# A one-core graph layer: the late sort in steps of four columns, two steps between VectorE and ScalarE redistributed

## The diff under test

60 columns are sorted on chip instead of 58, so 110 are scattered. After step 7 VectorE makes the one-hot matrices of two steps (four columns) in each instruction; the rings grow from 7 to 8 and from 2 to 4 places. In the hidden stage ScalarE scales the outward part out of PSUM (`hid_scale`), and ScalarE's `relu` goes: a very negative number is added to rows with no edge, and the rectifier is a maximum in the VectorE instruction that adds to x.

```diff
-PCOLS = 58
+PCOLS = 60
-RS, VT, VD = 7, 4, 3
+RS, RO, VT, VD = 8, 4, 4, 3
...
+            def sort_two(n):
+                shape = [TP, 2, VD, CH, 2]
+                o, r = n % RO, n % RS
+                dve.wait_ge(sort_hot, n - RO + 2)
+                dve.wait_ge(sort_act, n - RO + 2)
+                dve.tensor_tensor(row_one[:, o:o + 2, :, :], col_2[0:TP, 0:CH, :].unsqueeze(1).to_broadcast([TP, 2, CH, 2]),
+                                  of_two(at_2[:, 0, :], n, CH), ALU.is_equal).then_inc(sort_one, 2)
+                dve.wait_ge(sort_ps, n - RS + 2)
+                dve.wait_ge(sort_one, n + 2)
+                dve.tensor_tensor(row_1h[:, r:r + 2, 0:VD, :, :], row_one[:, o:o + 2, :, :].unsqueeze(2).to_broadcast(shape),
+                                  sort_v[:, n:n + 2, :, :].unsqueeze(3).to_broadcast(shape), ALU.mult)
+                dve.tensor_tensor(chunk_1h[:, r:r + 2, :, :], col_2[0:TP, 0:NCH, :].unsqueeze(1).to_broadcast([TP, 2, NCH, 2]),
+                                  of_two(at_2[:, 1, :], n, NCH), ALU.is_equal).then_inc(sort_hot, 2)
...
-            for n in range(EARLY + 1, PCOLS // 2):
-                sort_late(n)
+            sort_places(EARLY + 1)
+            sort_parts(EARLY + 1)
+            for n in range(EARLY + 2, PCOLS // 2, 2):
+                sort_two(n)
...
-            dve.tensor_scalar(valid[:, :], rs[:, :], 0.0, None, ALU.is_gt)
+            dve.tensor_scalar(shut[:, :], rs[:, :], 0.0, -3e38, ALU.is_le, ALU.mult)
...
             def hid_var(w):
-                dve.wait_ge(hn_ps, w + 1)
-                for i in range(2):
-                    t = 2 * w + i
-                    last = dve.tensor_scalar(comb[:, w % 2, i, :], bank[0][0:TP, (2 + i) * GH:(3 + i) * GH], rinv[:, t:t + 1], None,
-                                             ALU.mult)
-                own_step(last)
+                dve.wait_ge(node_ok, w + 1)
...
-                dve.tensor_tensor(upd[:, t % 2, :], upd_at(t), bias("g2"), ALU.add).then_inc(upd_ok, 1)
+                dve.scalar_tensor_tensor(upd[:, t % 2, :], upd_at(t), shut[:, t:t + 1], bias("g2"), ALU.add,
+                                         ALU.add).then_inc(upd_ok, 1)
...
-                dve.wait_ge(relu_ok, t + 1)
-                dve.tensor_tensor(rec[:, t, :], rec[:, t, :], upd[:, t % 2, :], ALU.add).then_inc(x1_ok, 1)
+                dve.wait_ge(upd_ok, t + 1)
+                dve.scalar_tensor_tensor(rec[:, t, :], upd[:, t % 2, :], 0.0, rec[:, t, :], ALU.max,
+                                         ALU.add).then_inc(x1_ok, 1)
...
+            def hid_scale(w):
+                act.wait_ge(hn_ps, w + 1)
+                if w >= 2:
+                    act.wait_ge(hn_ok, w - 1)
+                for i in range(2):
+                    t = 2 * w + i
+                    last = act.activation(comb[:, w % 2, i, :], bank[0][0:TP, (2 + i) * GH:(3 + i) * GH], ACT.Copy,
+                                          scale=rinv[:, t:t + 1])
+                last.then_inc(node_ok, 1)
...
-            def relu(t):
-                act.wait_ge(upd_ok, t + 1)
-                act.activation(upd[:, t % 2, :], upd[:, t % 2, :], ACT.Relu, scale=valid[:, t:t + 1]).then_inc(relu_ok, 1)
...
                 if w == NW - 1:
                     both(x2_copy, 0)
+                hid_scale(w - 1)
                 hid_std(w - 1)
                 hid_copy(w)
                 if w == NW - 1:
                     hid_relu(w - 1)
-                if w >= 2:
-                    both(relu, w - 2)
                 if w < NW - 1:
                     hid_relu(w - 1)
             both(x2_copy, 1)
+            hid_scale(NW - 1)
             hid_std(NW - 1)
             hid_relu(NW - 1)
-            both(relu, NW - 2)
             both(x2_copy, 2)
-            both(relu, NW - 1)
             both(x2_copy, 3)
```

More of the change, by code:

```diff
@@ L197, in build @@
         at_2 = place("at_2", E0 + 5496, [TP, 2, PCOLS], F16)
-        sort_v = place("sort_v", E0 + 5568, [TP, VT, PCOLS], F16)
+        sort_v = place("sort_v", E0 + 5568, [TP, PCOLS // 2, VD, 2], F16)
         sort_f = place("sort_f", E0 + 5712, [TP, PCOLS])
@@ L211, in build @@
         chunk_1h = place("chunk_1h", 14816, [TP, RS, NCH, 2], F16)
-        row_one = place("row_one", 16328, [TP, 2, CH, 2], F16)
-        row_1h = place("row_1h", 16584, [TP, RS, VT, CH, 2], F16)
+        row_one = place("row_one", 16544, [TP, RO, CH, 2], F16)
+        row_1h = place("row_1h", 17056, [TP, RS, VT, CH, 2], F16)
         got = place("got", 32216, [128, NCH, RW])
@@ L273, in build @@
         rinv = sb("rinv", [TP, NT])
-        valid = sb("valid", [TP, NT])
+        shut = sb("shut", [TP, NT])
         ws_sum = sb("ws_sum", [TP, E])
@@ L378, in build @@
             sem("out_split"))
-        hidi_ok, comb_ok = sem("hidi_ok"), sem("comb_ok")
-        hid_ps, hidc_ok, hn_ps, hvar_ok, hstd_ok, hn_ok, hT_ps, hidT_ok, upd_ps, upd_ok, relu_ok, x1_ok = (
+        hidi_ok, node_ok, comb_ok = sem("hidi_ok"), sem("node_ok"), sem("comb_ok")
+        hid_ps, hidc_ok, hn_ps, hvar_ok, hstd_ok, hn_ok, hT_ps, hidT_ok, upd_ps, upd_ok, x1_ok = (
             sem("hid_ps"), sem("hidc_ok"), sem("hn_ps"), sem("hvar_ok"), sem("hstd_ok"), sem("hn_ok"), sem("hT_ps"),
-            sem("hidT_ok"), sem("upd_ps"), sem("upd_ok"), sem("relu_ok"), sem("x1_ok"))
+            sem("hidT_ok"), sem("upd_ps"), sem("upd_ok"), sem("x1_ok"))
         var2_ok, std2_ok, x2T_ps, x2T_ok, log_ps, log_ok, lexp_ok, route_ok, route_ps = (
@@ L1082, in sort_values @@
                 dve.scalar_tensor_tensor(at_2[:, 0, :], s_hi[:, P0:EC], -float(CH), slot_i[:, P0:EC], ALU.mult, ALU.add)
-                dve.tensor_copy(sort_v[:, :, :], record_h[:, P0:EC, :].rearrange("p c k -> p k c"))
+                dve.tensor_copy(sort_v[:, :, :, :], record_h[:, P0:EC, 0:VD].rearrange("p (n j) k -> p n k j", j=2))
                 own_step(dve.tensor_copy(sort_f[:, :], record_h[:, P0:EC, VD]))
@@ L1240, in sort_places @@
                     dve.wait_ge(col_ok, 1)
[L1241 to L1244, removed]
+                if n >= RO:
+                    dve.wait_ge(sort_hot, n - RO + 1)
+                    dve.wait_ge(sort_act, n - RO + 1)
+                dve.tensor_tensor(row_one[:, n % RO, :, :], col_2[0:TP, 0:CH, :], of_pair(at_2[:, 0, :], n, CH),
                                   ALU.is_equal).then_inc(sort_one, 1)
@@ L1252, in sort_parts @@
                 dve.wait_ge(sort_one, n + 1)
[L1253 to L1267, removed]
+                dve.tensor_tensor(row_1h[:, n % RS, 0:VD, :, :], row_one[:, n % RO, :, :].unsqueeze(1).to_broadcast(shape),
+                                  sort_v[:, n, :, :].unsqueeze(2).to_broadcast(shape), ALU.mult).then_inc(sort_hot, 1)
@@ new lines, in of_two @@
+            def of_two(a, n, w):
+                return a[:, 2 * n:2 * n + 4].rearrange("p (a j) -> p a j", j=2).unsqueeze(2).to_broadcast([TP, 2, w, 2])
+            def sort_two(n):
[11 more added lines that the diff above has]
+                                  of_two(at_2[:, 1, :], n, NCH), ALU.is_equal).then_inc(sort_hot, 2)
@@ L1652, in act_parts @@
                 for j in range(2):
-                    last = act.activation(row_1h[:, n % RS, VD, :, j], row_one[:, n % 2, :, j], ACT.Copy,
+                    last = act.activation(row_1h[:, n % RS, VD, :, j], row_one[:, n % RO, :, j], ACT.Copy,
                                           scale=sort_f[:, 2 * n + j:2 * n + j + 1])
```

## What the kernel has to compute

```python
exp_e = exp(weight - m)
row_sum = segment_sum(exp_e, src)
atten_e = exp_e / (row_sum[src] + 1e-06)
Mfeat = xn @ Wm + bm
out0 = segment_sum(atten_e[:, None] * Mfeat[dst], src)      # outward
out1 = segment_sum(atten_e[:, None] * Mfeat[src], dst)      # inward
h = concatenate([out0, out1], axis=-1) @ W1 + b1
h = relu(layernorm(h, gamma, beta))
h = relu(h @ W2 + b2)
h = where(row_sum > 0, h, 0.0)
x = x + h + attention(xn)
x = x + one_of_8_experts(layernorm(x)) * prob_max
```

## Where the time went without the edit

| what | value |
|---|---|
| median of 3 runs | 491.04 us (488.83 to 491.35) |
| the profiled execution's own time | 485.82 us |
| its span in the trace | 483.7 us |
| mean granted TensorE clock | 0.976 of full speed |
| busy: PE / DVE / ACT / POOL | 423.9 / 377.7 / 272.8 / 193.6 us |
| chain that ended last: PE / POOL / DVE / ACT | 37% / 31% / 9% / 6% |
| late sort on VectorE: `row_one`, `row_1h`, `chunk_1h` | 22 of each, mean 293, 560 and 377 ns |
| a scatter issue on POOL (L498) | 112, mean 1,351 ns |

### Profiler output for the unedited kernel

How to read it: one execution, slowest core, us unless ns; L and a number is a source line. 1 busy time by engine, 2 the same in 40 slices (tenths; PEclk the granted TensorE clock), 3 DMA queues, 4 the chain that set the end, 5 groups by cost and what they waited for, 6 DMA issues and landing times.

```text
span 483.7 us, 8779 instructions
## 1 busy us (share of the span) xinstructions
PE 423.9 (88%) x2725; PEld 342.2 (71%) x2725; DVE 377.7 (78%) x743; ACT 272.8 (56%) x746; POOL 193.6 (40%) x156
## 2 busy tenths in 40 slices
PE   3987999999998999987777777899898857999992
PEld 1766888888876887956555555799876746888881
DVE  6899999988877886997999998477279974555552
ACT  2878597876652222662777777554335663565550
POOL 0558878877877677780000000000000007344321
PEclk9998999999999999999999999999999958999998
DMA  7991000000000000005000000000006974233210
GB/s 214 333 261 17 3 2 3 2 4 3 1 3 3 3 3 1 3 3 192 2 1 2 1 3 1 2 0 1 0 1 247 423 241 126 85 115 119 63 65 16
DMA packets 15613, 31.05 MB, mean 64 GB/s; under 512 B 7524, under 2 KB 8155, under 8 KB 14547
## 3 DMA queue, kind: packets, MB, share of 16 engines
q1 hardware_dynamic: 9266, 23.21, 14.4%
q0 software_dynamic: 6304, 7.30, 7.6%
HBM read 24.90 MB, written 7.37 MB: 67 GB/s over the span
## 4 chain that ended last, share of the span: by engine, by line
PE 37%; POOL 31%; issue 12%; DVE 9%; ACT 6%; DMA 2%; SPq 1%; ACTq 0%; DVEq 0%; POOLq 0%
POOL slots L498 31%; PE banks L770 9%; PE banks L923 6%; PE banks L576 5%; PE banks L789 4%; ACT adj L1690 4%; PE banks L782 2%; PE banks L906 2%; PE banks L914 2%; DMA rec<-in_x 1%; DVE stat L1410 1%; PE banks L855 1%; PE banks L762 1%; DVE rec L1408 1%; PE banks L933 1%
## 5 line engine op out<-in xcount | busy, mean ns | idle before, releaser
L498 POOL DMA_INDIRECT slots<-record,row_i x112 | 151.3, 1351 | 42.0 <-issue 42.0
L509 POOL DMA_INDIRECT rec<-x_rows,get_i x17 | 18.2, 1071 | 187.3 <-DMA x_rows<-factors 182.4
L1690 ACT ACTIVATE adj<-banks x108 | 58.3, 589 | 30.2 <-PE banks L770 28.9
L770 PE MATMUL banks<-d_hot,s_hot 128*128 128x251 f16 x432 | 59.8, 276 | 2.2 <-DVE s_hot L1328 1.9
L576 PE MATMUL banks<-w_hi,xT_hi 128*125 128x512 f32 (+1 forms) x144 | 54.1, 376 | 3.0 <-ACT v_sb L1637 2.7
L576 PE MATMUL banks<-w_hi,xT_lo 128*125 128x512 f32 (+1 forms) x144 | 53.4, 371 | 0.0
L576 PE MATMUL banks<-w_lo,xT_hi 128*125 128x512 f32 (+1 forms) x144 | 53.3, 370 | 0.0
L1625 ACT ACTIVATE q_sb<-q_sb,hmax 125x64 f32<-125x64 f32 x80 | 26.7, 336 | 27.8 <-DVE hmax L1161 27.8
L770 PEld LDWEIGHTS banks<-d_hot,s_hot 128*128 128x128 f16 x432 | 33.4, 97 | 9.6 <-issue 2.5
L576 PEld LDWEIGHTS banks<-w_hi,xT_hi 128*125 128x125 f32 x144 | 27.1, 188 | 8.8 <-ACT v_sb L1637 3.0
L518 POOL DMA_INDIRECT out<-o_sb,out_i x17 | 17.1, 1006 | 39.1 <-DVE o_sb L1514 39.1
(11 more groups left out here) (312 smaller groups left out, 1080.4 us busy)
## 6 DMA issues: line engine op xcount, KB each, us to landing
w_raw<-in_w2f SPq DMA_DIRECT2D x4, 1024.0 KB, 8.8
w_raw<-in_wqkv SPq DMA_DIRECT2D x3, 1024.0 KB, 11.1
x_rows<-rec SPq DMA_DIRECT2D x10, 224.0 KB
w1a<-in_w1f SPq DMA_DIRECT2D x1, 2048.0 KB, 7.5
w1b<-in_w1f SPq DMA_DIRECT2D x1, 2048.0 KB, 16.6
b_sb<-in_b2f SPq DMA_DIRECT2D x1, 2048.0 KB, 22.2
slots<-record,row_i POOLq DMA_INDIRECT x112
rec<-in_x SPq DMA_DIRECT2D x1, 1120.0 KB
```

The source lines that it names most:

```text
L498: pool.indirect_dma_start(slots, bass.IndirectOffsetOnAxis(ap=row_i[:, c:c + 1], axis=0), record[:, c, :], None).then_inc(slot_st, 16)
L770: mm = pe.matmul(flat_banks[:, bass.ds(at_in, AW)], s_hot[:, n % DB, i, q, :, j], d_hot[:, n % DB, q, :, j], start=False, stop=(i == WT - ...
L1690: act.activation(adj[:, bass.ds(w, BW2)], flat_banks[0:TP, bass.ds(out_at, BW2)], ACT.Copy).then_inc(win_ok, 1)
```

## Measured

New time over old: 1.0104, so slower.

The change made the kernel slower: 493.09 us median (491.45 to 497.07, 15 runs) against 489.11 us (485.42 to 491.35, 15 runs). The ratio is 1.0104 with a 95% interval of 1.008 to 1.0128, so 5.1 us more (3.9 to 6.3 us); the two medians alone differ by 4.0 us. The profiled executions took 494.47 us after and 485.82 us before.

What follows compares the result with a forecast made beforehand. GpSimd's scatters were taken to bound the sort's end up to 219.1 us, VectorE the hidden stage from 357 us on. 491.04 - 3.2 + 3.0 gave about 490.8 us; predicted 490.6 us, range 487.4 to 493.0 us.

Steps and rivals of the forecast that it cites:

- two stages that cancel: End of the scatters and hidden stage: 3.2 us gained in the first, 3.0 us lost in the second.
- The scaling is late in the fourth and fifth window: Hidden stage, ScalarE's scaling behind router copies: VectorE's addition moves from 364.15 to near 366.2 us, then 370.86 to about 374.3 us.
- The 3.4 us less the 0.4 us remain: Hidden stage: VectorE idles for the late scaling, 3.4 us, less 0.4 us saved waiting on the rectifier: 3.0 us more.
- All of the 3.2 us counts: End of the late sort: two scatters fewer bring the read-back of the slots, and so the adjacency, 3.2 us earlier.
- The pace of the sort: Late sort: four columns take VectorE about 1.9 us instead of 2.3, so the sort ends near 216.5 us.
- The strongest way to the slower side: Late sort doesn't keep its pace, hiding the two scatters' gain, while the hidden stage still pays: about 494 us.
- The cost of ScalarE's copy ahead of the scaling in the first windows: Hidden stage, windows 0 to 2: the scaling stands behind a copy on ScalarE and costs 0.2 to 0.3 us each.

## Looking back

### Why the prediction was wrong

It gave 490.6 us, 487.4 to 493.0 us, with no change as the likeliest case; 493.09 us and a ratio of 1.0104 came out. It started from 491.04 us, the median of three runs, where the fifteen runs give 489.11 us, so the two times lie nearer together than the two changes: 0.4 us less was forecast, and 5.1 us more came. It foresaw two stages that cancel: 3.2 us gained at the end of the scatters, 3.0 us lost in the hidden stage. It saw where the hidden stage would lose; both sizes were wrong, and both against the kernel. The sort half of the change alone gained 1.3 us and the hidden-stage half alone lost 6.0 us.

**The main cause of the slowdown** is ScalarE's order in the hidden stage: the scaling that VectorE's addition needs stands behind router copies that wait for later work of TensorE. The hidden-stage half of the change alone is slower by a ratio of 1.0122 (6.0 us); with the scaling moved ahead of those copies, and nothing else, it is 1.0025, the same as before. The sort half alone is 0.9973.

**The scaling is late in the fourth and fifth window: right.** The prediction put the fifth window's addition 3.4 us later. In the trace of the hidden-stage half alone it comes 28.6 us after the first addition instead of 25.1 us: 3.5 us. With the whole change it came 5.6 us later, as the clock fell there in the windows before, too.

**"The 3.4 us less the 0.4 us remain": wrong, the first step that failed.** The prediction took the tail, from the fifth window's addition to the routing's first product, as it was, less two short waits for the rectifier. With the hidden-stage half alone it took 23.1 us instead of 20.9 us before. VectorE's idling made TensorE idle too: it waited 3.00 us for the normalised rows, where it had waited 1.57 us, the granted clock went from 1.00 to 0.50, that is from the 2.4 GHz level to the 1.2 GHz level, and 16 router products then took 3.37 us instead of 1.81 us, so that VectorE had to wait 1.3 us for TensorE. With idle matmuls in TensorE's waits and the scaling still late the clock stayed at 1.00 until 388 us, the tail took 19.8 us, and the ratio went from 1.0122 to 1.0032. So without the clock the tail gives back 1.1 us, and the half clock costs 3.3 us. The granted clock of whole executions points the same way: on average over all runs it is 0.964 with the hidden-stage half alone, 0.971 with the idle matmuls and 0.968 in the kernel before. The Trainium skill, "TensorE: Matmul & The Clock Gate", section "HAM oscillation — how this bites in real kernels", describes a kernel whose waits between bursts of matmuls throttle TensorE again and again; this case's trace agrees in that the clock is 0.50 behind the 3.00 us wait.

A late scaling is not the only thing that brings the lower clock. With only the sort half changed, its product cut in two, and the hidden stage as it was, TensorE waited the same 1.57 us as before the change, and the clock still fell to 0.58 and the tail took 23.3 us. How often each kernel has such a drop, one trace of each doesn't show.

**"All of the 3.2 us counts": wrong, the second step.** The pace of the sort was right: four columns took VectorE 1.92 us where 1.9 us was estimated, and TensorE was through at 216.4 us. What failed is the silent assumption that the scatters keep their pitch of 1.49 to 1.68 us while VectorE's instructions get longer. With a four-column product of 0.96 us each scatter took 1.61 us instead of 1.19 or 1.38 us, one per step, and the last landed 0.4 us later than with 112 of them. With only that product cut into two of 0.56 us, the scatters were back at 1.19 us and 1.49 us apart, the read-back went out at 214.0 us instead of 218.7 us, and the kernel took 482.76 us instead of 486.67 us. The Trainium skill, "SBUF — State Buffer", section "🔬 SBUF: two separate sides", says that VectorE and GpSimd share a port pair as an exclusive lock, held for a whole instruction, also by a VectorE instruction with two SBUF inputs when GpSimd reads SBUF. The traces agree where the product is under way first: an issue was longer by what was left of it, less 0.13 us (0.42 us longer with 0.55 us left, 0.19 us with 0.32 us left). They show nothing of it the other way round: a product that began 0.10 us behind an issue took its 0.56 us as ever. So it is the length of the single instruction, not VectorE's busy share, that sets the 0.42 us.

**The strongest way to the slower side** was to be a late sort that hides the two scatters' gain, with about 494 us. The gain was indeed hidden, but by the scatters and not by the sort, and the rest of the loss came from the clock; that 494 us is near the measured time is luck.

**The cost of ScalarE's copy ahead of the scaling in the first windows** was put at 0.2 to 0.3 us each. With the hidden-stage half alone the additions of the second and third window come 0.4 and 0.6 us later than before, counted from the first one. In the profiled run of the whole change the clock fell for a time as early as 350 us, behind a TensorE wait of 1.83 us, and the second addition came 7.2 us after the first instead of 5.7 us; the hidden-stage half alone (6.1 us) had no such drop, behind a wait of the same 1.83 us.

### What to carry to other kernels

When work moves to an engine that runs its list in order, look at what stands ahead of it there and what that waits for: moving the short scaling before two router copies took 4.7 us off the kernel, and even then the whole move to ScalarE gained nothing (1.0025). Price a new idle gap of TensorE with the clock behind it, not only with its length: the lower clock cost the tail 3.3 us, almost as much as the 3.5 us of delay before it. And beside GpSimd's indirect DMAs, cut VectorE's long instructions: fewer and longer ones save VectorE's fixed cost and can take more from the scatters than they give.

### What the runs showed of the hardware

A scatter issue on GpSimd takes 1.19 us when no two-input product of VectorE is under way as it begins. It took 1.38 us when it began 0.24 us into a product of 0.56 us, and 1.61 us when it began 0.4 us into one of 0.96 us. With the 0.30 us between two issues the last makes 1.91 us, VectorE's step of 1.92 us, and the two stay in step.

A VectorE instruction with a tensor in PSUM, an addend per partition and a bias (`scalar_tensor_tensor`, 125x512) took 1.40 us a pair where the plain addition took 1.27 us; the maximum and addition in SBUF cost the same 0.67 us as the plain addition.

TensorE's clock fell behind waits of 1.26 to 3.00 us in the hidden stage and at the start of the expert stage. A wait's length alone doesn't tell it: behind 1.57 us it stayed at 1.00 in the kernel before and fell to 0.58 in the kernel whose sort was changed alone, with the product in two; behind 1.83 us it stayed at 1.00 with the hidden-stage half alone and fell to 0.77 (348 to 352 us) after the whole change. Nine idle matmuls, 4 us of TensorE's time in waits, were worth 0.9% of the kernel.
